# First image's group norm in two pairs of chunks, and the first scan's identity products in 64 columns

**Profile.** One profiled execution on the slowest core, in us unless ns is written; L12 is line 12 of the kernel. 1 busy time (PEld: TensorE's weight loads), 2 busy tenths in 40 slices (PEclk: granted clock), 3 DMA queues, 4 the chain that ended last, 5 costly groups with the idle time before them and its releaser, 6 DMA issues.

```text
span 251.2 us, 11069 instructions
## 1 busy us (share of the span) xinstructions
PE 246.5 (98%) x4492; PEld 218.9 (87%) x4492; DVE 168.1 (67%) x655; ACT 97.7 (39%) x231; POOL 87.7 (35%) x138
## 2 busy tenths in 40 slices
PE   8999999999999999999999999999999999999995
PEld 2778787888699999999997887788887999999995
DVE  2789468377767777777788866684777555555453
ACT  2144855424954434443445467744267000000000
POOL 0208002035347665677633400000063532343432
PEclk9999999999999999999999999999999999999999
DMA  6999100000000000000000000000000000011212
GB/s 210 401 364 420 72 1 0 3 0 0 0 4 4 0 0 0 0 0 0 0 1 3 0 0 4 0 0 0 3 1 0 5 0 0 0 42 63 84 63 84
DMA packets 5200, 11.49 MB, mean 46 GB/s; under 512 B 832, under 2 KB 3264, under 8 KB 4672
## 3 DMA queue, kind: packets, MB, share of 16 engines
q1 hardware_dynamic: 4752, 10.73, 11.5%
q10 hardware_dynamic: 432, 0.56, 0.7%
HBM read 9.19 MB, written 2.10 MB: 45 GB/s over the span
## 4 chain that ended last, share of the span: by engine, by line
PE 94%; DVE 2%; DMA 2%; POOL 1%; issue 1%; DVEq 0%; POOLq 0%
PE banks L528 46%; PE banks L393 22%; PE banks L476 11%; PE banks L405 6%; PE banks L336 2%; PE banks L437 2%; DMA x<-in_x 2%; PE banks L459 1%; PE banks L499 1%; POOL rstd L1110 1%; DVE st L735 1%; PE banks L510 1%; PE banks L371 0%; PE banks L360 0%; PE banks L349 0%
## 5 line engine op out<-in xcount | busy, mean ns | idle before, releaser
L528 PE MATMUL banks<-state,wc 128*64 128x64 f32 x3712 | 110.4, 223 | 0.1
L528 PEld LDWEIGHTS banks<-state,wc 128*64 128x64 f32 x3712 | 110.0, 138 | 0.3 <-DVE state L979 0.2
L393 PE MATMUL banks<-xn,w 128*128 128x256 f32 x256 | 60.8, 385 | 0.0
L393 PEld LDWEIGHTS banks<-xn,w 128*128 128x128 f32 x256 | 46.9, 190 | 7.8 <-issue 2.3
L963 DVE SCALAR_TENSOR_TENSOR state<-banks,negb,inb 128x64 f32<-128x64 f32 x116 | 29.3, 281 | 24.2 <-PE banks L528 24.1
L1110 POOL TENSOR_TENSOR rstd<-gvar,mhalf 128x2 f32<-128x2 f32 (+3 forms) x13 | 15.8, 1221 | 78.5 <-DVE gvar L810 74.7
L969 DVE SCALAR_TENSOR_TENSOR sloped<-banks,par,share 128x64 f32<-128x64 f32 x120 | 30.9, 281 | 14.1 <-PE banks L528 12.5
L476 PE MATMUL banks<-probT,xT 128*128 128x256 f32 x128 | 28.9, 379 | 0.0
L476 PEld LDWEIGHTS banks<-probT,xT 128*128 128x128 f32 x128 | 24.3, 190 | 3.3
L671 ACT COPY banks<-inb 128x256 f32 (+1 forms) x28 | 10.6, 377 | 31.1 <-DVE state L979 28.1
L642 ACT ACTIVATE rel<-banks,par 128x256 f32<-128x256 f32 x32 | 13.4, 472 | 20.3 <-PE banks L393 20.3
(11 more groups left out here) (115 smaller groups left out, 239.2 us busy)
## 6 DMA issues: line engine op xcount, KB each, us to landing
w<-in_w SPq DMA_DIRECT2D x2, 1024.0 KB, 12.9
xT<-in_xT SPq DMA_DIRECT2D x4, 512.0 KB, 12.3
wc<-in_wc SPq DMA_DIRECT2D x2, 1024.0 KB, 17.9
result<-xh SPq DMA_DIRECT2D x15, 128.0 KB, 1.8
x<-in_x SPq DMA_DIRECT2D x3, 512.0 KB, 8.7
x<-in_x SPq DMA_DIRECT2D x1, 256.0 KB, 4.3
x<-in_x ACTq DMA_DIRECT2D x1, 256.0 KB, 4.4
w<-in_w ACTq DMA_DIRECT2D x1, 256.0 KB, 4.9
```

The lines of the kernel that those rows point to most:

```text
L393: mm = nc.tensor.matmul(bank[2 + m // 2][:, m % 2 * POS:(m % 2 + 1) * POS], w3[l][:, k, m * P:(m + 1) * P], xn_s[:, k], start=(k == 0), st ...
L528: mm = nc.tensor.matmul(bank[K * h + m][c:c + TILE, 0:COLS], wc[l][:, k, m * P + c:m * P + c + TILE], inb[:, 0, k] if zeroth else state[:, ...
```

**Starting point.**

| what | before |
|---|---|
| time, median of 3 runs | 253.15 us (253.0 to 253.29) |
| the profiled execution's own time | 252.99 us |
| its span | 251.2 us |
| TensorE busy (PE) | 246.5 us, 98% |
| VectorE (DVE) / ScalarE (ACT) / GpSimd (POOL) busy | 168.1 / 97.7 / 87.7 us |
| chain that ended last | PE 94%, DVE 2%, DMA 2%, POOL 1%, issue 1% |
| granted TensorE clock | 9 tenths or more in all 40 slices |

**Computes.**

```python
def _gn(v, G=32, eps=1e-05):
    g = v.reshape(B_, G, C_ // G, H_, W_)
    m = jnp.mean(g, axis=(2, 3, 4), keepdims=True)
    s = jnp.var(g, axis=(2, 3, 4), keepdims=True)
    return ((g - m) / jnp.sqrt(s + eps)).reshape(v.shape)
...
def _L1_conv_ref(feature, conv_w, conv_b, prelu_a):
    def step(prev, x_i):
        y = jnp.einsum('oc,nch->noh', Wc, prev) + conv_b[None, :, None]
        y = jnp.where(y >= 0, y, prelu_a * y)
        cur = y + x_i
        return (cur, cur)
    ... scan forward over the columns, then back
...
x = x + _L0_conv_ref(_gn(x), ...)   # attention
x = x + _L1_conv_ref(_gn(x), ...)   # scan
x = x + _L2_conv_ref(_gn(x), ...)   # attention
x = x + _L3_conv_ref(_gn(x), ...)   # scan
```

**Patch.** The first image's norm is taken in two pairs of chunks, each with its own centring, variance and power; the means of all four chunks are one product behind the second pair's centring. `centre` is loaded on ScalarE's queue and no longer ahead of `gavg` on SyncE's. VectorE computes the sign constants (`signs`, `signed_constants`) behind the normalised chunks of the first image instead of amid the norm. The filler products ahead of the narrow branches are six and no longer seven. In step 0 of the first scan each identity product becomes two products of 64 output channels. Counters of semaphores follow (`signalled`).

```diff
-WARM_VARIANCES = [7, 6, 4, 7]
+WARM_VARIANCES = [6, 6, 0, 7]
...
-            sp.dma_start(centre[:], a["centre"]).then_inc(s_gavg, 16)
             sp.dma_start(gavg[:], a["gavg"]).then_inc(s_gavg, 16)
...
+            def pair_deviations(p):
+                s = norm[0]
+                ks = slice(p * K // 2, (p + 1) * K // 2)
+                deviations = bank[6 + p][:, 0:K // 2 * SETS].rearrange("p (c s) -> p c s", s=SETS)
+                pe.wait_ge(s.stats, (p + 1) * K // 2)
+                pe.wait_ge(s_gavg, 32)
+                nc.tensor.matmul(deviations, centre[:, 0], st[:, ks, :, 1], start=True, stop=False)
+                nc.tensor.matmul(deviations, centre[:, 1], st[:, ks, ::-1, 1], start=False, stop=True).then_inc(s.dev, 1)
+
+            def first_means():
+                out = bank[4][:, 0:K * SETS].rearrange("p (c s) -> p c s", s=SETS)
+                nc.tensor.matmul(out, gavg[:], st[:, 0:K, :, 1], start=True, stop=True).then_inc(norm[0].mean, 1)
+
+            def pair_variances(p):
+                s = norm[0]
+                ks = slice(p * K // 2, (p + 1) * K // 2)
+                out = bank[2 * p][:, 0:K // 2 * SETS]
+                pe.wait_ge(s.svar, p + 1)
+                nc.tensor.matmul(out, gavg[:], svar[:, ks], start=True, stop=False)
+                pe.wait_ge(s.vadd, p + 1)
+                nc.tensor.matmul(out, gavg[:], dev2[:, ks], start=False, stop=True).then_inc(s.var, 1)
...
-                    nc.tensor.matmul(bank[m][:, 0:COLS], ident[:], inb[:, 1, m], start=False, stop=True,
-                                     skip_group_check=True).then_inc(s.y[m], 1)
+                    for c in range(0, P, TILE):
+                        mm = nc.tensor.matmul(bank[m][c:c + TILE, 0:COLS], ident[:, c:c + TILE], inb[:, 1, m],
+                                              start=False, stop=True, skip_group_check=True)
+                    mm.then_inc(s.y[m], 1)
...
                 keep_warm(WARM_STATS[l], WARM_BANK[l])
-                if centred(l, r):
+                if l == 0:
+                    pair_deviations(0)
+                    keep_warm(WARM_MEANS[l], WARM_BANK[l])
+                    pair_deviations(1)
+                    first_means()
+                    pair_variances(0)
+                    keep_warm(WARM_MEANS[l], WARM_BANK[l])
+                    pair_variances(1)
+                elif centred(l, r):
...
             act.dma_start(x0[:, 0, K // 2:], a["x"][:, 0, K // 2:]).then_inc(s_half[1], 16)
+            act.dma_start(centre[:], a["centre"]).then_inc(s_gavg, 16)
             act.dma_start(w12[0][:], a["w12_0"]).then_inc(s_w12[0], 16)
...
+            def pair_norms():
+                s = norm[0]
+                pairs = [slice(p * K // 2, (p + 1) * K // 2) for p in range(2)]
+
+                def sets(b):
+                    return bank[b][:, 0:K // 2 * SETS].rearrange("p (c s) -> p c s", s=SETS)
+
+                for p, ks in enumerate(pairs):
+                    image_stats(0, 0, range(p * K // 2, (p + 1) * K // 2))
+                    dve.wait_ge(s.stats, (p + 1) * K // 2)
+                    nc.vector.tensor_scalar(svar[:, ks], st[:, ks, :, 2], SETS / POS, EPS, ALU.mult, ALU.add)\
+                        .then_inc(s.svar, 1)
+                for p, ks in enumerate(pairs):
+                    dve.wait_ge(s.dev, p + 1)
+                    link(nc.vector.tensor_copy(dev[:, ks], sets(6 + p)))
+                    nc.vector.tensor_tensor(dev2[:, ks], dev[:, ks], dev[:, ks], ALU.mult).then_inc(s.vadd, 1)
+                dve.wait_ge(s.var, 1)
+                nc.vector.reduce_sum(gvar[:, pairs[0]], sets(0), AX_X).then_inc(s.gvar, 1)
+                dve.wait_ge(s.mean, 1)
+                link(nc.vector.reduce_sum(gmean[:, 0:K], bank[4][:, 0:K * SETS].rearrange("p (c s) -> p c s", s=SETS), AX_X))
+                nc.vector.tensor_scalar(gneg[:, 0:K], gmean[:, 0:K], -1.0, None, ALU.mult).then_inc(s.neg, 1)
+                dve.wait_ge(s.var, 2)
+                nc.vector.reduce_sum(gvar[:, pairs[1]], sets(2), AX_X).then_inc(s.gvar, 1)
...
                 if l == 0:
-                    image_stats(l, 0)
+                    pair_norms()
+                    normalise_first(l)
+                    signs()
+                    signed_constants()
...
-                    pool.wait_ge(s.gvar, r + 1)
                     for c in range(c0, c1, width):
+                        pool.wait_ge(s.gvar, c // width + 1 if (l, r) == (0, 0) else signalled(l, r))
                         nc.gpsimd.tensor_tensor(rstd[:, c:c + width], gvar[:, c:c + width], mhalf[:, c:c + width],
                                                 ALU.pow).then_inc(s.rstd, 1)
```

More of the change, by code:

```diff
@@ L276, in centred, with signalled @@
         def centred(l, r):
-            return (l, r) in ((0, 0), (1, 1), (3, 1))
+            return (l, r) in ((1, 1), (3, 1))
+        def signalled(l, r):
+            return r + 1 if l else r + 2
         def in_halves(l, r):
@@ L354, in group_variances @@
                 c0, c1 = norm_rounds(l)[r]
-                pe.wait_ge(s.vadd, r + 1)
+                pe.wait_ge(s.vadd, signalled(l, r))
                 if in_halves(l, r):
@@ L368, in set_deviations @@
                 pe.wait_ge(s.stats, c1)
-                if l == 0:
-                    pe.wait_ge(s_gavg, 32)
                 nc.tensor.matmul(out, centre[:, 0], st[:, c0:c1, :, 1], start=True, stop=False)
                 nc.tensor.matmul(out, centre[:, 1], st[:, c0:c1, ::-1, 1], start=False, stop=True).then_inc(s.dev, 1)
+            def pair_deviations(p):
[17 more added lines that the diff above has]
+                nc.tensor.matmul(out, gavg[:], dev2[:, ks], start=False, stop=True).then_inc(s.var, 1)
             def summed_variances(l, r):
@@ L804, in variances @@
                 c0, c1 = norm_rounds(l)[r]
-                dve.wait_ge(s.var, r + 1)
+                dve.wait_ge(s.var, signalled(l, r))
                 if in_halves(l, r):
@@ L1061, in first_image @@
                         half_stats(0, (k,))
[L1062 to L1068, removed]
+                    set_variances(l, 0)
+                    variances(l, 0)
                     image_stats(l, 1, range(K // 2))
-                normalise_first(l)
-                if l == 2:
+                    normalise_first(l)
                     image_stats(l, 1, range(K // 2, K))
```

**Effect.** The edit hardly moved the run time (-0.25%).

| what | before | after |
|---|---|---|
| median of 14 runs | 253.2 us | 252.51 us |
| ratio, 95% interval | | 0.9975 (0.9968 to 0.9982) |
| profiled execution, its span | 252.99, 251.2 us | 252.22, 250.4 us |
| TensorE busy | 246.5 us | 245.8 us |

A forecast was written before the change was run, and what follows sets the result against it. The prediction took TensorE to bound the kernel: 253.15 us, less 0.98 at the first scan step, plus 0.27 in the first image's norm, gives 252.44. It predicted 252.45 us, range 251.9 to 253.0.

The forecast's parts named there:

- The gain: First scan step: identities as 16 half-width products join the stream, 40 times 33 ns is 1.33 us instead of 2.31, 0.98 gained.
- The loss: First image's norm: a longer TensorE queue starts the first pair's product on squared deviations, then GpSimd's power, 0.27 us later.
- the start of centring: First image's norm: earlier statistics win little because the 13 fillers are kept; start moves from 6.50 to some 6.3 us.
- The queue of eight products: First image's norm: the first pair's product on squared deviations stands eighth; seven steps of 0.22 us lead to about 7.84.
- VectorE nearly keeps up: First scan step: VectorE's chain starts earlier too and nearly keeps up with the shortened TensorE work; no separate size given.
- The strongest way to a slower kernel: First scan step, paced by VectorE and ScalarE, gains 0.2 us; queue and later centring matrices cost 0.8 us: 253.75 us.

**Why the time was forecast rightly, from terms of which one was wrong and one missing.**

The forecast was 252.45 us, from 0.98 us gained at the identity products of the first scan step and 0.27 us lost in the first image's norm; 252.51 us was measured. The gain was right by its mechanism and its size. The loss was mis-sized, a pause of VectorE was missing, and it is luck that the two made up for each other.

The main cause is the split of the identity products. A whole 128-column identity product stood four times amid half-width products. In the chain of waits of the kernel before it looks like this:

```profile
70.05 0.59 PE banks L510 x4
70.64 0.50 PE banks L528 x12
71.14 0.36 PE banks L510 x2
71.50 0.50 PE banks L528 x12
72.00 0.36 PE banks L510 x2
```

After the change a single identity takes 0.12 us instead of 0.36, and twelve half-width products between two identities 0.35 us instead of 0.50: a whole product cost 0.24 us more by itself and 0.15 us at the change from one width to the other. From the first identity product to the next step it took 1.28 us instead of 2.31. With the split alone, and VectorE's code shifted by ten idle instructions so that the pause described below fell off the path, the kernel took 252.15 us against 253.13: 0.98 us (0.63 to 1.32), the forecast's figure, which it reached by counting 40 products at 33 ns each. The Trainium skill, page "TensorEngine Tiling (Array Packing)", section "Tiling Modes", says that a change of tiling mode drains TensorE. The trace agrees in that the 0.15 us stand where the widths change and are gone with one width; a drain as such it does not show.

The loss in the first image was mis-sized. The forecast took the start of centring to move only from 6.50 to 6.3 us, and the product on the squared deviations to begin at 7.84. Measured were 6.00 and 7.66, and the narrow branches started at 9.75 us instead of 9.72. The queue of eight products was nearly as long as forecast (6.00 to 7.66 is 1.66 us, forecast 1.54), but the 13 fillers ahead of it were done earlier: they took 4.96 us instead of 5.17. In both executions TensorE ran fillers without a break from 1.20 us on, one every 0.43 us at first (512 columns each, so 1.2 GHz), and one every 0.21 to 0.22 us (2.4 GHz) from the filler at 5.35 us on after the change and from that at 5.78 us on before. The rows of the granted clock read 1.00 from 4.4 to 6.4 us in both, so the level is read from the fillers here. When the faster level came differed between executions of all these kernels, and the 13 fillers took 4.31 to 5.73 us, so the earlier start is luck of this execution.

Eight kernels were profiled, four with the norm in pairs and four without. With the pairs the product on the squared deviations began at 7.66 to 7.85 us, without them at 7.54 to 7.74; the branches began at 9.75 to 9.94 us, mean 9.87, against 9.69 to 9.89, mean 9.79. That is a loss of some 0.09 us and not of 0.27, and smaller than the spread within either four. With the norm in pairs alone and the pause moved away, the kernel took 253.42 us against 253.13, ratio 1.0016 (1.0 to 1.0033), so a small loss is possible. From the first statistics to the branches it took 4.67 to 4.82 us with the pairs and 4.68 to 5.01 us without. What speaks against the pairs is that their first statistics began at 5.07 to 5.27 us, and without them at 4.88 to 5.04. What speaks for the new order of loads is that TensorE stood idle ahead of the centring until `gavg` had landed in two of the four without pairs (0.32 and 0.47 us), and in none of the four with them. No run moved the loads alone, so neither is shown to come from their order.

The missing term is a pause of VectorE. The forecast said that VectorE nearly keeps up in the first scan step, which held, and counted only what VectorE computes. The change gives VectorE four more instructions ahead of the first scan, and so the addition of the bias to the scan's first inputs moved from place 189 to place 193 of its program, where VectorE stops for about 0.37 us. The addition started 0.51 us after the normalisations' end instead of 0.14, and TensorE's first identity product waited for it. Four one-column clearings added to VectorE's code of the old kernel, and nothing else, made that kernel 0.37 us slower (253.41 against 253.04, ratio 1.0017, 1.0007 to 1.0027) and brought the same 0.51 us of idle time. Six clearings in the changed kernel took the idle time away; the kernel then took 252.30 us against 253.04, but TensorE stood still for 0.29 us two steps later in the profiled execution, so the time does not give the pause's price there. The old kernel has the pause too, by 0.2 us on the second of VectorE's products with the PReLU's slope, where TensorE's slow identity products covered it.

So the forecast's sum held because two errors nearly cancel: 0.27 us of loss forecast in the first image, where nearly nothing was lost, and a pause of 0.37 us that it did not have. In the profiled executions 1.03 us was gained at the identities, and all that lies ahead of them cost 0.30 us (0.37 us of pause, less 0.07 us by which the work around it was earlier): 0.73 us, close to the 0.77 us by which these executions differ, and to the forecast's 0.71.

The strongest way to a slower kernel, that VectorE and ScalarE go on pacing the first step so that only 0.2 us is gained there, did not come about: with the split, VectorE's third and fourth products with the slope ran from 71.53 to 72.00 us, where before the fourth waited for TensorE and began only at 72.40.

**What to carry to other kernels.**

Here a product of another width amid a stream of half-width products cost more than its own length; put it into the stream's width and count it at the stream's rate. Where a change adds instructions to an engine, look for "issue" time ahead of an instruction whose waits were over, and compare its place in that engine's program: a few idle instructions added in a slack stretch tell such a pause from a real dependency. Two parts of a change should be measured apart with that pause moved off the path, or each part carries a cost that isn't its own.

**What the runs showed of the hardware that was not expected.**

- Whatever VectorE's instruction 193 was, it came late: by about 0.37 us as the bias addition (three kernels) and by 0.2 us as the second product with the slope (two kernels). Moved onto an instruction that waits 0.6 us for GpSimd, the pause no longer showed (three kernels). What the engine does at that place is not shown, and other places of its program were not examined.
- The Trainium skill, page "Runtime: NRT & Kernel Launch", section "Instruction fetch mechanics", says that an engine's code is refilled in 16 KiB blocks and that crossing into the next is mostly hidden. The page of the profile lists nine instruction packets of 0.15 MB together on one queue and seven of 0.06 MB on another. In the five executions with the pause one packet of the second queue, of 8 KB, starts 0.66 to 0.71 us behind the start of the late instruction; in the three without, that packet starts at 65.7 to 65.9 us, 2.4 us ahead of instruction 193. So a packet of code moves with the pause. That the pause is such a crossing would fit, but no run here shows it, and 0.37 us of the pause was not hidden.
- Added instructions that compute nothing moved the whole kernel by 0.37 us one way. The other way, they shortened the first scan step of the kernel with the split alone by 0.2 us (1.52 to 1.31 us); its time went from 0.78 to 0.98 us below that of before, a difference within the intervals.
